# Second layer norm of an RWKV-style block: row scalings and plain transposes in place of a diagonal product and a bias product

## The diff under test

The bias product and the diagonal product are gone, with the diagonal matrices. VectorE still centres each row and multiplies by ln2_w; then the row is scaled in place by its reciprocal deviation, the even tile of a half by VectorE and the odd tile by ScalarE. TensorE transposes the tiles as it does for the last layer norm. The bias ln2_b is now one value per partition in vecs, added by ScalarE and VectorE while they split the turned half. Both halves are turned into banks 0 and 6 (the second half before: banks 5 and 7). ScalarE makes the first high part of in_w after zB_rev and not ahead of it, the second one after the split of the first half; it scales the odd tile of the second half after two chunks and not three, and does the second split ahead of chunk kf0.4. VectorE normalises the second half before it forms the doubled residual of tiles 0 and 1.

```diff
-LN1_W, LN1_B, DECAY, FIRST, B_IN = 0, 2, 4, 6, 8
+LN1_W, LN1_B, LN2_B, DECAY, FIRST, B_IN = 0, 2, 4, 6, 8, 10
-            return (ps[:, 5], ps[:, 7]) if event == "mix1" else (ps[:, 0], ps[:, 6])
+            return ps[:, 0], ps[:, 6]
# ScalarE
-            def odd_diagonal(h):
+            def normalise_odd(h):
-                e = LN.index(f"mix{h}")
+                e, j = LN.index(f"mix{h}"), 2 * h + 1
+                act.wait_ge(scaled_ready, h + 1)
                 act.wait_ge(rstd_ready, nth(VARIANCES, f"mix{h}"))
-                a.activation(diag[:, 2 * h + 1, :], ident[:, 0:P], ACT.Identity, scale=ln_rstd[:, e, 1:2])\
-                    .then_inc(odd_diag_ready, 1)
+                a.activation(normed[:, j, :], normed[:, j, :], ACT.Identity, scale=ln_rstd[:, e, 1:2])\
+                    .then_inc(odd_normed_ready, 1)
             def split_high(event):
...
-                a.activation(act_a[:, 0, c], bank_a[:, c], ACT.Identity).then_inc(high_ready, 1)
-                a.activation(act_b[64:128, c], bank_b[64:128, c], ACT.Identity).then_inc(high_ready, 1)
+                bias_a, bias_b = ((vecs[:, LN2_B:LN2_B + 1], vecs[up, LN2_B + 1:LN2_B + 2]) if event[:3] == "mix"
+                                  else (0.0, 0.0))
+                a.activation(act_a[:, 0, c], bank_a[:, c], ACT.Identity, bias=bias_a).then_inc(high_ready, 1)
+                a.activation(act_b[up, c], bank_b[up, c], ACT.Identity, bias=bias_b).then_inc(high_ready, 1)
# ScalarE, order of work
+            act.wait_ge(z_ready, nth(NUMS, "B"))
+            a.activation(zB_rev[:], zB[:, ::-1], ACT.Identity).then_inc(zb_rev_ready, 1)
             act.wait_ge(in_in, 16)
             high_part(in_w, raw_in, in_high, 0)
-            act.wait_ge(z_ready, nth(NUMS, "B"))
-            a.activation(zB_rev[:], zB[:, ::-1], ACT.Identity).then_inc(zb_rev_ready, 1)
+            a.preload_act_table_set("gelu_and_others")
+            normalise_odd(0)
+            split_high("mix0")
             high_part(in_w, raw_in, in_high, 1)
-            a.preload_act_table_set("gelu_and_others")
-            odd_diagonal(0)
-            split_high("mix0")
-            for m in range(3):
+            for m in range(2):
                 take_ring(f"kf0.{m}")
-            odd_diagonal(1)
-            for m in range(3, 5):
+            normalise_odd(1)
+            for m in range(2, 4):
                 take_ring(f"kf0.{m}")
             split_high("mix1")
-            take_ring("kf0.5")
+            for m in range(4, NH):
+                take_ring(f"kf0.{m}")
# VectorE
-                    ins = v.scalar_tensor_tensor(normed[:, j, :], src, mean_var[:, 1, j, 0:1], ln2[:, 0, :],
+                    ins = v.scalar_tensor_tensor(normed[:, j, :], src, mean_var[:, 1, j, 0:1], ln2_w[:],
                                                  ALU.subtract, ALU.mult)
-                ins.then_inc(normed_ready, 1)
+                ins.then_inc(scaled_ready, 1)
-            def even_diagonal(h):
+            def normalise_even(h):
...
-                v.tensor_scalar(diag[:, 2 * h, :], ident[:, 0:P], ln_rstd[:, e, 0:1], None, ALU.mult)\
-                    .then_inc(even_diag_ready, 1)
+                v.tensor_scalar(normed[:, j, :], normed[:, j, :], ln_rstd[:, e, 0:1], None, ALU.mult)\
+                    .then_inc(normed_ready, 1)
# VectorE, split_low
-                    v.scalar_tensor_tensor(dst, bank[r, c], 1.0, high.bitcast(F32), ALU.mult, ALU.subtract)\
+                    bias = vecs[r, LN2_B + part:LN2_B + part + 1] if event[:3] == "mix" else 0.0
+                    v.scalar_tensor_tensor(dst, bank[r, c], bias, high.bitcast(F32), ALU.add, ALU.subtract)\
                         .then_inc(low_ready, 1)
# VectorE, order of work (second half)
             attention_means(1, read)
+            scale_rows(1)
+            normalise_even(1)
             doubled_residual(0)
             doubled_residual(1)
-            centre_scale(1)
-            even_diagonal(1)
             split_low("mix1")
# TensorE
-            def bias_columns(h):
...
-                mm(bank_a[:, half(h)], ln2[:, 1, 0:P], one, start=True, stop=False)
-                mm(bank_b[:, half(h)], ln2[:, 1, C - P:C], one, start=True, stop=False)
-            def scaled_columns(h):
...
-                    mm(bank_a[:, c], normed[:, j, 0:P], diag[:, j, :], start=False, stop=last)
-                    ins = mm(bank_b[:, c], normed[:, j, C - P:C], diag[:, j, :], start=False, stop=last)
             def transposes(event):
...
-                pe.wait_ge(low_ready, 2 * e)
+                if e:
+                    pe.wait_ge(low_ready, 2 * e)
                 for j in (2 * h, 2 * h + 1):
                     c = slice(j * P, (j + 1) * P)
+                    if event[:3] == "mix" and j % 2:
+                        pe.wait_ge(odd_normed_ready, h + 1)
                     nc.tensor.transpose(bank_a[:, c], normed[:, j, 0:P], eye)
                     ins = nc.tensor.transpose(bank_b[:, c], normed[:, j, C - P:C], eye)
# TensorE, order of work
-            bias_columns(0)
             keep_warm(ring_bank("kf0.0"), 1)
-            scaled_columns(0)
+            transposes("mix0")
             keep_warm(ring_bank("kf0.0"), 2)
...
             chunks("kf", 0, kf_w, range(3, 5))
-            bias_columns(1)
-            scaled_columns(1)
+            transposes("mix1")
             chunks("kf", 0, kf_w, range(5, NH))
```

More of the change, by code:

```diff
@@ L86, in tower @@
         minus_half = sb("minus_half", [P, 2, 2])
-        ln2 = sb("ln2", [P, 2, C])
-        diag = sb("diag", [P, NT, P])
+        ln2_w = sb("ln2_w", [P, C])
         ids = sb("ids", [P, NT], I32)
@@ L153, in tower @@
         t_filled, high_ready, low_ready = sem("t_filled"), sem("high_ready"), sem("low_ready")
-        even_diag_ready, odd_diag_ready = sem("even_diag_ready"), sem("odd_diag_ready")
+        scaled_ready, odd_normed_ready = sem("scaled_ready"), sem("odd_normed_ready")
         key_filled, keys_s_filled, value_filled = sem("key_filled"), sem("keys_s_filled"), sem("value_filled")
@@ L240, in _ @@
             sp.dma_start(wo_w[:], w_wo).then_inc(wo_in, 16)
-            sp.dma_start(ln2[:], w_ln2).then_inc(ln2_in, 16)
+            sp.dma_start(ln2_w[:], w_ln2).then_inc(ln2_in, 16)
             sp.dma_start(raw_in[:], w_in).then_inc(in_in, 16)
@@ L363, in affine @@
                 return a.activation(dst, src, ACT.Identity, scale=vecs[r, col:col + 1], bias=vecs[r, col + 2:col + 3])
-            def odd_diagonal(h):
-                e = LN.index(f"mix{h}")
+            def normalise_odd(h):
+                e, j = LN.index(f"mix{h}"), 2 * h + 1
+                act.wait_ge(scaled_ready, h + 1)
                 act.wait_ge(rstd_ready, nth(VARIANCES, f"mix{h}"))
-                a.activation(diag[:, 2 * h + 1, :], ident[:, 0:P], ACT.Identity, scale=ln_rstd[:, e, 1:2])\
-                    .then_inc(odd_diag_ready, 1)
+                a.activation(normed[:, j, :], normed[:, j, :], ACT.Identity, scale=ln_rstd[:, e, 1:2])\
+                    .then_inc(odd_normed_ready, 1)
             def split_high(event):
-                c, (bank_a, bank_b) = half(int(event[-1])), ln_banks(event)
+                c, up, (bank_a, bank_b) = half(int(event[-1])), slice(64, 128), ln_banks(event)
                 act.wait_ge(t_filled, nth(LN, event))
-                a.activation(act_a[:, 0, c], bank_a[:, c], ACT.Identity).then_inc(high_ready, 1)
-                a.activation(act_b[64:128, c], bank_b[64:128, c], ACT.Identity).then_inc(high_ready, 1)
+                bias_a, bias_b = ((vecs[:, LN2_B:LN2_B + 1], vecs[up, LN2_B + 1:LN2_B + 2]) if event[:3] == "mix"
+                                  else (0.0, 0.0))
+                a.activation(act_a[:, 0, c], bank_a[:, c], ACT.Identity, bias=bias_a).then_inc(high_ready, 1)
+                a.activation(act_b[up, c], bank_b[up, c], ACT.Identity, bias=bias_b).then_inc(high_ready, 1)
             def take(dst, src, func=ACT.Identity, scale=1.0):
@@ L561, in last_shift, with scale_rows @@
                     .then_inc(shift_ready, 1)
-            def centre_scale(h):
+            def scale_rows(h):
                 dve.wait_ge(ln2_in, 16)
@@ L567, in centre_scale @@
                     src = resid[:, j, :] if h else attention_bank(j)
-                    ins = v.scalar_tensor_tensor(normed[:, j, :], src, mean_var[:, 1, j, 0:1], ln2[:, 0, :],
+                    ins = v.scalar_tensor_tensor(normed[:, j, :], src, mean_var[:, 1, j, 0:1], ln2_w[:],
                                                  ALU.subtract, ALU.mult)
-                ins.then_inc(normed_ready, 1)
-            def even_diagonal(h):
-                e = LN.index(f"mix{h}")
+                ins.then_inc(scaled_ready, 1)
+            def normalise_even(h):
+                e, j = LN.index(f"mix{h}"), 2 * h
+                dve.wait_ge(scaled_ready, h + 1)
                 dve.wait_ge(rstd_ready, nth(VARIANCES, f"mix{h}"))
```

(23 more changed lines are left out.)

## What the kernel has to compute

```python
h = table[ids]                            # 8 x 512 x 192
x0 = layernorm(h)
k, v, r = project(ln(x0, ln1_w, ln1_b))   # bidirectional WKV scan y
x1 = x0 + sigmoid(r) * y @ Wo_a.T
g = (x1 - mean) / sqrt(var + 1e-5) * ln2_w + ln2_b          # layer norm 2
x2 = x1 + sigmoid(g @ Wr_f.T) * (square(relu(g @ Wk_f.T)) @ Wv_f.T)
h = h + x2
out = h + gelu(layernorm(h) @ ffn_in.T + in_bias) @ ffn_out
```

## Where the time went without the edit

| | before |
|---|---|
| time, median of 3 | 80.5 us (80.09 to 80.55) |
| profiled execution | 80.58 us |
| span of its slowest core | 78.5 us (cores 77.5 to 78.5) |
| PE busy | 69.2 us (88%) |
| DVE busy | 49.4 us (63%) |
| ACT busy | 40.1 us (51%) |
| POOL busy | 35.1 us (45%) |
| granted TensorE clock, stages from 34.0 us on | 1.00 |

### Profiler output for the unedited kernel

The page is one execution under the profiler, slowest core; times in us unless marked ns, Lnnn a source line. Parts: engine busy times, 40 slices in busy tenths (PEclk is TensorE's granted clock), DMA queues, the critical chain, the costliest instruction groups (busy, mean ns, idle before and its releaser), DMA issues.

```text
span 78.5 us, 1126 instructions; the slowest of 8 cores (77.5 to 78.5 us)
## 1 busy us (share of the span) xinstructions
PE 69.2 (88%) x380; PEld 56.0 (71%) x380; DVE 49.4 (63%) x123; ACT 40.1 (51%) x81; POOL 35.1 (45%) x39
## 2 busy tenths in 40 slices
PE   0299959999992969999999999999999999999970
PEld 0287634444430328889979999999979989999960
DVE  3622686799999979947859459985638734101110
ACT  6001028739999999999235456600212773580000
POOL 1087962088099999850306899940200120000000
DMA  0671139999981000000000000000000000100111
GB/s 1 67 271 25 25 38 279 161 301 288 317 305 68 0 4 0 0 4 8 0 0 0 0 0 0 8 0 0 0 0 0 0 0 0 57 2 0 50 50 50
DMA packets 2581, 4.67 MB, mean 59 GB/s; under 512 B 641, under 2 KB 1606, under 8 KB 2576
## 3 DMA queue, kind: packets, MB, share of 16 engines
q1 hardware_dynamic: 2384, 4.50, 20.7%
q0 software_dynamic: 192, 0.10, 0.7%
HBM read 4.50 MB, written 0.39 MB: 62 GB/s over the span
## 4 chain that ended last, share of the span: by engine, by line
PE 55%; ACT 15%; DMA 13%; issue 5%; POOL 4%; DVE 3%; SPq 0%; POOLq 0%; DVEq 0%
PE ps L1034 17%; DMA raw_kf<-in_w_kf 8%; PE ps L935 6%; PE ps L926 3%; PE ps L929 3%; PE ps L931 3%; PE ps L927 3%; PE ps L932 3%; DMA h<-in_table,rows 3%; POOL h L310 3%; PE ps L1001 3%; ACT new_in L386 2%; DMA ids<-in_ids 2%; ACT new_in L394 2%; ACT ps L387 2%
## 5 line engine op out<-in xcount | busy, mean ns | idle before, releaser
L959 PE MATMUL ps<-still 128*128 128x512 f32 x26 | 8.4, 470 | 3.4 <-DVE still L759 3.4
L265 POOL TENSOR_TENSOR ln_rstd<-ln_arg,minus_half 128x2 f32<-128x2 f32 x4 | 2.8, 702 | 16.5 <-DVE ln_arg L543 16.5
L959 PEld LDWEIGHTS ps<-still 128*128 128x128 f32 x26 | 5.7, 228 | 4.5 <-DVE still L759 3.4
L1034 PE MATMUL ps<-vf_w,hid 128*128 128x192 f32 x48 | 8.3, 326 | 0.0
L1034 PE MATMUL ps<-out_w,hid 128*128 128x192 f32 x48 | 8.1, 326 | 0.0
L439 ACT ACTIVATE hid<-ps,vecs 128x256 f32<-128x256 f32 x12 | 5.7, 474 | 4.7 <-PE ps L932 3.5
L1034 PEld LDWEIGHTS ps<-out_w,hid 128*128 128x128 f32 x48 | 7.8, 190 | 0.0
L1034 PEld LDWEIGHTS ps<-vf_w,hid 128*128 128x128 f32 x48 | 7.7, 190 | 0.0
L752 DVE TENSOR_TENSOR resid<-ps,resid 128x192 f32<-128x192 f32 x4 | 1.4, 357 | 9.0 <-PE ps L1034 9.0
L310 POOL DMA_INDIRECT h<-in_table,rows x4 | 4.2, 1056 | 3.9 <-issue 3.9
L437 ACT ACTIVATE hid<-ps 128x256 f32<-128x256 f32 x12 | 4.4, 385 | 2.7 <-PE ps L1001 1.3
(11 more groups left out here) (182 smaller groups left out, 201.6 us busy)
## 6 DMA issues: line engine op xcount, KB each, us to landing
raw_kf<-in_w_kf SPq DMA_DIRECT2D x2, 384.0 KB, 4.7
raw_in<-in_w_in SPq DMA_DIRECT2D x1, 768.0 KB, 9.4
vf_w<-in_w_vf SPq DMA_DIRECT2D x1, 576.0 KB, 10.4
out_w<-in_w_out SPq DMA_DIRECT2D x1, 576.0 KB, 11.3
qkv_w<-in_w_qkv SPq DMA_DIRECT2D x1, 416.0 KB, 4.3
out<-resid SPq DMA_DIRECT2D x4, 96.0 KB, 1.6
wo_w<-in_w_wo SPq DMA_DIRECT2D x1, 288.0 KB, 7.1
raw_rf<-in_w_rf SPq DMA_DIRECT2D x1, 192.0 KB, 6.6
```

The source lines that it names most:

```text
L265: g.tensor_tensor(ln_rstd[:, e, :], ln_arg[:, e, :], minus_half[:, 0, :], ALU.pow).then_inc(rstd_ready, 1)
L959: mm(bank, still[:, 0:P], still[:], start=True, stop=True)
L1034: ins = mm(o, hid[:, m, j * P:(j + 1) * P], w[:, m, :], start=(m == 0), stop=(m == NH - 1))
```

## Measured

Run time went down by 1.1%.

| | before | after |
|---|---|---|
| time, median | 80.53 us (lowest 80.09) | 79.71 us (lowest 79.44) |
| profiled execution | 80.58 us | 79.85 us |
| span of its slowest core | 78.5 us | 77.8 us |
| PE busy | 69.2 us | 67.4 us |
| DVE busy | 49.4 us | 51.2 us |

The ratio is 0.989, with a 95% interval of 0.985 to 0.993: about 0.9 us faster, where 1.9 us was forecast, and 0.1 us outside the range. One execution of each kernel (84.74 us before, 81.65 us after) was disturbed: it counts in the medians of the table, which are 80.50 and 79.57 us without it, and not in the ratio.

A forecast was written before the change was run, and what follows sets the result against it. TensorE was taken to bound the kernel around the change. Savings of 1.27 us in the second half and 0.6 us in the first made 1.9 us: 80.5 - 1.9 = 78.6 us, range 77.9 to 79.6.

The forecast's parts named there:

- The step that failed: Behind the chunks: everything, VectorE's squares included, starts from work that moves along, so the end comes 1.9 us earlier.
- The 0.34 us of slack of the squares: First tile's gate: late VectorE squares, with only 0.34 us of slack, might lose part of the gain; no separate chance given.
- Second half: Bias product to next chunk on TensorE: 1.76 us of turning becomes 0.49 us for four plain transposes, saving 1.27 us.
- First half: Scaling to split, paced by the reciprocal deviation: the split starts 0.5 to 0.65 us earlier, taken as 0.6.
- The even tile: First half, scaling before the transposes: 0.34 us of work, ready near 38.65 us.
- the odd tile: First half, 192 columns scaled on ScalarE, where 128 took 0.40 us: ready near 38.8 us.
- the 0.69 us from the first transpose to the split: First half: start of four transposes to split takes 0.69 us, as in the last layer norm; split at 39.35 to 39.5.
- the bias would cost nothing as an operand: In the split: the bias is an operand of instructions that run anyway, so no time was added for it.
- The half of in_w that moved behind the split: ScalarE, first half: the moved 0.83 us fits in the 1.3 us in which ScalarE waits for the first chunk.
- The clock: TensorE, less filled while waiting, gets 1.2 instead of 2.4 GHz for a stretch: 82.3 us; called unlikely, any slowdown 0.03.
- The price of that risk: Second-half chunks on TensorE: 3.7 us would take 7.4 at the lower clock, ending at 78.6 + 3.7 = 82.3 us.

## Review

### Why the prediction was half right: the gain was made, and half of it was lost on VectorE

The prediction was 78.6 us, 1.9 us faster, in a range of 77.9 to 79.6. The measured time is 79.71 us, ratio 0.989 (0.985 to 0.993), some 0.9 us faster.

**Main cause.** The change brings the second half's first chunk 1.76 us forward on TensorE. But VectorE's six squares, which the first tile's gate waits for in VectorE's order, grew from 5.61 to 7.42 us. The first gate came only 0.03 us earlier, and the transposes of the last layer norm 0.95 us earlier, so 0.81 us was lost; the 0.95 us is left because the second tile's gate no longer waited for TensorE and followed 1.05 us after the first, for 1.95 before. The squares grew because each of them, with both inputs in SBUF, ended only 0.27 to 0.29 us after the GpSimd operation that ran beside it, and they now meet both of GpSimd's long low parts of in_w (2.02 and 1.99 us) in full; alone such a square took 0.41 us. With those two operations moved behind GpSimd's squares, and nothing else altered in the program, VectorE's squares took 4.23 us and the kernel 78.31 us, 0.977 of before (0.973 to 0.982; before took 80.16 us in that session). The same move in the old kernel changed nothing (80.19 us, ratio 1.001, 0.998 to 1.004), as TensorE sets its pace there.

**It is a lock, not a shared bandwidth.** With the low parts cut into four operations of 384 columns, GpSimd was busy longer with them (4.62 us for 3.97) and the kernel was faster, 78.76 us, 0.981 of before (0.976 to 0.985) and not 0.989: VectorE finished one square for each operation of GpSimd. The Trainium skill, page "SBUF — State Buffer", section "Who interferes with whom", says that a VectorE instruction with two SBUF inputs contends with a GpSimd instruction that reads SBUF, and that the port pair which the two share is an exclusive lock; these traces agree, with 2.06 us for a square beside an operation of 2.03 us. That is a reason to price the squares by the GpSimd operations beside them, which the forecast did not do.

**The step that failed** was that behind the chunks everything, the squares included, would move along with its work. VectorE's squares did start earlier: counted from the start of the products of zB with wo_w, which the change does not touch, by 11.70 - 10.16 = 1.54 us. GpSimd's long operations did not: by the same count they started 11.81 - 10.60 = 1.21 us later than in the old kernel, because ScalarE now splits the second half before it takes chunk kf0.4, so that GpSimd's square of that chunk waited 1.40 us. With chunk kf0.4 taken first again, the low parts started 1.65 us sooner and the kernel took 78.70 us, 0.979 of before (0.975 to 0.984), while the split of the second half stayed where it was. The 0.34 us of slack of the squares was seen and named as the way in which part of the gain might be lost, but it was given neither a size nor a place in the range. The sign that was there to read: six squares of equal shape that took 0.41 to 2.06 us in the old kernel. A mean of 998 ns per square is not a price that travels with the instruction.

**Second half, right in the difference.** Forecast was 1.27 us, as 1.76 us of turning with the bias and diagonal products less 0.49 us for four transposes. The 1.76 was read from the chain and the 0.49 from starts in the timeline. By starts alone, turning took TensorE 45.23 - 43.56 = 1.67 us before:

```profile
43.56 0.60 PE L897 MATMUL ps<-ident,ln 128*128 128x256 f32 x2
...
45.23 0.36 PE L926 MATMUL ps<-act_a,kf_w 128*128 128x256 f32 x1
```

and 43.69 - 43.29 = 0.40 us after. Both terms were 0.09 us large, and it was luck that this cancelled in the difference. From the first chunk of the first half to that of the second the time fell from 6.48 to 5.19 us, by 1.29.

**First half, right but 0.1 us large.** The split was to start 0.6 us earlier, and started 0.56 us earlier (4.28 us after the start of the products of zB with wo_w, for 4.84). The even tile, the odd tile and the 0.69 us from the first transpose to the split came as forecast. But the first chunk behind it came only 5.37 - 4.90 = 0.47 us earlier by the same count. The step that missed is that the bias would cost nothing as an operand: the split on ScalarE took 0.38 us before and 0.47 us after, the one on VectorE 0.42 us and 0.48 us. By the Trainium skill, page "ScalarE: Activation LUTs", section "What ACT_TABLE_LOAD costs", each per-partition pointer operand of an activation adds about 93 ns; the trace agrees, with 0.09 us. The half of in_w that moved behind the split fitted into ScalarE's wait, as forecast: it took 0.85 us there, and ScalarE still waited 0.35 us for the first chunk.

**The clock, rightly taken as unlikely.** The forecast named a fall of TensorE's clock to 1.2 GHz, with less work to fill its waits, as the strongest way to a slower kernel, and as unlikely. TensorE lost the bias product that filled its wait in the first half (busy 1.56 of 2.30 us from 38.0 to 40.3), and the granted clock stayed at 1.00, which is the 2.4 GHz level, in each stretch from 38 to 60 us, with TensorE idle for 0.55 us in the first half and for 0.95 us ahead of the last layer norm's transposes. The price of that risk was 0.1 us large: the six second-half chunks took 50.57 - 47.00 = 3.57 us, and not 3.7.

**Where the forecast would have held.** With the low parts late on both sides the change is worth 80.19 - 78.31 = 1.88 us, and in the new kernel the transposes of the last layer norm start 1.74 us ahead of the old one's. Apart from the 0.1 us of the bias, what was missing was the second engine on the path.

### What to carry to other kernels

When a change frees the engine that sets the pace, check the engine with the least slack behind it with the durations that it will have in its new company, not with those that it had: here a VectorE square with both inputs in SBUF ended 0.28 us after the GpSimd operation beside it, however long that was. Look for equal instructions of unequal length in the trace before, and for whom they ended with. Long GpSimd operations that are not urgent belong behind the short ones that are, or are cut up; and an order swap on a third engine (here ScalarE) has to be followed to the engine that it feeds.

### What the runs showed of the hardware that was not expected

VectorE and GpSimd, both working from SBUF, went in step: in the changed kernel GpSimd's operations ended at 47.21, 49.19 and 51.15 us, and VectorE's squares at 47.49, 49.47 and 51.43. It costs GpSimd too: its square took 0.79 us where a square of VectorE was still running as it began, and 0.61 us where none was, as at 45.43 us. A wait of this kind is in no list of waits, as no semaphore is in it: it shows as a longer instruction, and the engine counts as busy. This is most of why VectorE's busy time rose from 49.4 to 51.2 us for the same number of instructions, 123.
